# First attention of a two-layer block: queries and keys as float32r strips in TensorE row tiles

**Profiler page.** How to read it: one execution, slowest core, us unless ns; L and a number is a source line. 1 busy time by engine, 2 the same in 40 slices (tenths; PEclk the granted TensorE clock), 3 DMA queues, 4 the chain that set the end, 5 groups by cost and what they waited for, 6 DMA issues and landing times. The chain is left out here.

```text
span 1014.7 us, 18410 instructions
## 1 busy us (share of the span) xinstructions
PE 927.3 (91%) x6112; PEld 450.6 (44%) x6112; DVE 662.4 (65%) x1142; ACT 593.1 (58%) x1016; POOL 93.7 (9%) x147
## 2 busy tenths in 40 slices
PE   4378999999999999997899999749999999999998
PEld 2122222222222222222688888524545484454575
DVE  5476777777777777774575555625676648666533
ACT  2205777777777777777422222427787837877631
POOL 5200000000000000003011321101000000000000
PEclk9557999999999999999799999779999999999999
DMA  1554000000000000001200100094424241300001
GB/s 47 63 73 51 2 0 0 0 1 1 1 1 1 1 0 0 1 0 33 76 17 16 31 16 16 17 108 64 63 33 62 32 64 25 40 1 1 1 1 42
DMA packets 29571, 25.50 MB, mean 25 GB/s; under 512 B 3344, under 2 KB 29136, under 8 KB 29520
## 3 DMA queue, kind: packets, MB, share of 16 engines
q1 hardware_dynamic: 29520, 24.78, 16.2%
HBM read 6.22 MB, written 1.05 MB: 7 GB/s over the span
## 5 line engine op out<-in xcount | busy, mean ns | idle before, releaser
L579 DVE TENSOR_REDUCE tops<-pair 128x1024 f32 (+1 forms) x256 | 304.1, 1221 | 82.1 <-PE pair L345 81.1
L504 ACT ACTIVATE probs<-bank 128x512 f32<-128x512 f32 x496 | 276.9, 596 | 100.9 <-PE bank L358 96.1
L358 PE MATMUL bank<-arena,k_op 96*128 (+1 forms) x496 | 190.4, 387 | 12.6 <-DMA arena<-neg_t 6.8
L345 PE MATMUL pair<-k_op,arena 96*128 96x512 bf16 x512 | 181.3, 401 | 15.6 <-DMA arena<-parts 8.4
L1227 ACT ACTIVATE probs<-pair 128x1024 f32<-128x1024 f32 x192 | 147.5, 812 | 56.7 <-PE pair L1106 56.6
L1123 PE MATMUL bank<-probs,v_sb 128*64 128x512 f32 (+3 forms) x768 | 155.7, 489 | 0.1
L365 PE MATMUL bank<-probs,v_op 128*32 128x512 f32 x1024 | 137.9, 611 | 3.8 <-ACT probs L504 2.6
L358 PEld LDWEIGHTS bank<-arena,k_op 96*128 96x128 bf16 x496 | 48.0, 97 | 193.3 <-ACT probs L504 144.8
L1323 DVE TENSOR_SCALAR probs<-probs 128x1024 f32<-128x1024 f32 (+3 forms) x160 | 86.2, 539 | 32.9 <-ACT probs L1227 31.6
L1106 PE MATMUL pair<-arena 96*64 96x512 bf16 (+3 forms) x768 | 97.4, 334 | 8.2 <-DMA arena<-parts 4.8
L783 PE MATMUL pair<-x_parts,w_parts 128*128 128x512 f32 x384 | 98.8, 407 | 1.7 <-DVE work L866 1.2
(11 more groups left out here) (131 smaller groups left out, 756.0 us busy)
## 6 DMA issues: line engine op xcount, KB each, us to landing
arena<-parts SPq DMA_DIRECT2D x132, 128.0 KB, 4.9
x<-x_in SPq DMA_DIRECT2D x4, 256.0 KB, 3.3
w_up<-gate_w SPq DMA_DIRECT2D x8, 128.0 KB, 2.1
w_up<-up_w SPq DMA_DIRECT2D x8, 128.0 KB, 2.2
w_down<-down_w SPq DMA_DIRECT2D x8, 128.0 KB, 2.2
out<-x SPq DMA_DIRECT2D x4, 256.0 KB, 2.3
wv_sb<-wv SPq DMA_DIRECT2D x1, 512.0 KB, 4.1
wo_sb<-wo SPq DMA_DIRECT2D x1, 512.0 KB, 4.4
```

The lines of the kernel that those rows point to most:

```text
L345: mm = nc.tensor.matmul(pair_banks[i % 2][:, half, :], q_op[:, u, h, P * t:P * (t + 1)], k_op[:, bt * SEQ + half * CH:bt * SEQ + (half + 1 ...
L358: nc.tensor.matmul(score_bank(u, h), k_op[:, bt * SEQ + P * kt:bt * SEQ + P * (kt + 1)], q_op[:, u, h, :], start=True, stop=True).then_inc ...
L504: nc.scalar.activation(probs[:, 2 * (kt % 2) + h // 2, h % 2, :], score_bank(u, h), ACT.Exp, scale=SCALE0).then_inc(s_exp, 1)
L579: nc.vector.tensor_reduce(tops[:, u, i // HG, i % HG:i % HG + 1], pair_banks[i % 2][:, :, :], axis=AX.XY, op=ALU.max).then_inc(s_red, 1)
```

**Timings so far.**

- median of 3 executions: 1016.74 us (1015.3 to 1019.09)
- the profiled execution's own time: 1016.43 us
- span in its profile: 1014.7 us
- TensorE busy (PE): 927.3 us, 91%
- VectorE busy (DVE): 662.4 us, 65%
- ScalarE busy (ACT): 593.1 us, 58%
- GpSimd busy (POOL): 93.7 us, 9%

**Task.**

```python
def _L0_attn_ref(x, Wq, Wk, Wv):          # x is the layer norm of the (2, 1024, 128) input
    q = (x @ Wq.T).reshape(B, S, NH, DK).transpose(0, 2, 1, 3)
    k = x @ Wk.T
    v = x @ Wv.T
    dist = jnp.einsum('bhqd,bkd->bhqk', q, k) * scale
    dist = jax.nn.softmax(dist, axis=-1)
    att = jnp.einsum('bhqk,bkd->bhqd', dist, v)
    return att.transpose(0, 2, 1, 3).reshape(B, S, DIM_V)
```

**Change tried.** Queries and keys are split into two float32r parts (high and rest) by VectorE and GpSimd. A head's operand is a strip of 32 partitions: high times high, rest times high and high times rest fill 24 rows, and two more rows take the query's maximum in two parts. The weights are laid out so that the projection itself writes each head's strip three times; nothing is copied by DMA any more. Four heads lie in the four 32-row tiles of TensorE. One maximum step is now two heads against 512 keys, into the two halves of a pair of banks, and one reduction (same 128x1024 elements) gives two columns, so the halves of the keys are joined by one small maximum at the end. The maxima reach the strips by a transpose on TensorE and an addition of the whole 128x512 query tile on VectorE. Queries are projected a unit at a time, three units ahead, from ring buffers. The scores rotate through three banks, the value products run two steps behind, the residual addition goes to GpSimd, the layer norm's normalisation of two chunks does as well, and the loops over units are unrolled. The diff, cut:

```diff
-    q_op = arena[:, :].rearrange("r (u h n) -> r u h n", u=UNITS, h=HG)
-    k_op = sb("k_op", [STACK, TOKENS], BF16)
+    DEPTH = 4
+    probs = space[:, 0:DEPTH * HG * CH].rearrange("p (s h n) -> p s h n", s=DEPTH, h=HG)
+    Q_RING = 4
+    k_op = sb("k_op", [P, TOKENS], F32R)
+    q_op = sb("q_op", [P, Q_RING, CH], F32R)
+    MAXES = 2 * TPC * 2
+    EARLY = 8
+    Q_AHEAD = 3
+    LAG = 2
+    def maxima(u, kt):
+        ahead = [EARLY + 2 * kt + n for n in range(2)]
+        return [(u + 1 + i // MAXES, i % MAXES) for i in ahead if u + 1 + i // MAXES < UNITS]
+    score_tiles = [banks[0], banks[1], banks[3]]
...
         @block.tensor
+            def project_q(u, bank):
+                c, g = u // GROUPS, u % GROUPS
+                nc.tensor.matmul(bank[:, :], wq_sb[:, g, :], xnT[:, CH * c:CH * (c + 1)], start=True, stop=True).then_inc(s_qproj, 1)
+            def maximum(u, i):
+                half, t, hp = i // (2 * TPC), (i // 2) % TPC, i % 2
...
+                keys = SEQ * batch(u) + CH * half
+                for n in range(2):
+                    strip = slice(32 * (2 * hp + n), 32 * (2 * hp + n) + 3 * DH0)
+                    mm = nc.tensor.matmul(maximum_home[u, i][:, n, :], q_op[strip, u % Q_RING, P * t:P * (t + 1)],
+                                          k_op[strip, keys:keys + CH], start=True, stop=True)
+                mm.then_inc(s_mx, 1)
+            def scores(u, kt, h):
+                if score_freed[u, kt, h] is not None:
+                    pe.wait_ge(*score_freed[u, kt, h])
+                strip = slice(32 * h, 32 * h + 3 * DH0 + 2)
+                keys = SEQ * batch(u) + P * kt
+                nc.tensor.matmul(score_home[u, kt, h][:, :], k_op[strip, keys:keys + P], q_op[strip, u % Q_RING, :],
+                                 start=True, stop=True).then_inc(s_sc, 1)
+            def rows(u):
+                pe.wait_ge(s_tparts, u + 1)
+                pe.wait_ge(*row_freed[u])
                 for t in range(TPC):
+                    mm = nc.tensor.transpose(row_home[u][:, P * t:P * (t + 1)], top_wide[:, t, :], ident[:])
+                mm.then_inc(s_turn, 1)
...
+            for u in range(UNITS):
+                pe.wait_ge(s_full, u + 1)
                 for kt in range(KT):
+                    s = KT * u + kt
+                    for h in range(2):
+                        scores(u, kt, h)
+                    if s >= LAG:
+                        values(s - LAG)
+                    for h in range(2, HG):
+                        scores(u, kt, h)
+                    for v, i in maxima(u, kt):
+                        maximum(v, i)
+                    q = projects(u, kt)
+                    if q is not None:
+                        pe.wait_ge(*query_freed[q])
+                        project_q(q, query_home[q])
+                    if gives_outputs(u, kt):
                         outputs(u - 1)
+                    if gives_rows(u, kt):
+                        rows(u + 1)
...
         @block.vector
             def reduce(u, i):
+                nc.vector.tensor_reduce(tops[:, half, t, 2 * hp:2 * hp + 2], maximum_home[u, i][:, :, :], axis=AX.X,
                                         op=ALU.max).then_inc(s_red, 1)
                 if i == MAXES - 1:
+                    nc.vector.tensor_tensor(top[:], tops[:, 0, :, :], tops[:, 1, :, :], ALU.max).then_inc(s_top, 1)
+            def add_rows(u):
+                full = q_op[:, u % Q_RING, :]
+                dve.wait_ge(s_turn, u + 1)
+                nc.vector.tensor_tensor(full, row_home[u], full.bitcast(F32), ALU.add).then_inc(s_full, 1)
...
         @block.gpsimd
+            def split(raw, rest, target, done, count):
+                nc.gpsimd.tensor_tensor(pool_scaled, raw, wide(split_ops.factor[:, 0:1]), ALU.mult).then_inc(s_pool_scaled, 1)
+                nc.gpsimd.tensor_tensor(pool_excess, pool_scaled, raw, ALU.subtract).then_inc(s_pool_excess, 1)
+                nc.gpsimd.tensor_tensor(pool_rest, raw, wide(rest), ALU.mult).then_inc(s_pool_rest, 1)
+                nc.gpsimd.tensor_tensor(pool_high, pool_scaled, pool_excess, ALU.subtract).then_inc(s_pool_high, 1)
+                nc.gpsimd.tensor_tensor(target, pool_rest, pool_high, ALU.subtract).then_inc(done, 1)
...
         @block.sync
-                for n, (part, _) in enumerate(PRODUCTS0):
-                    sp.dma_start(q_rows[DH0 * n:DH0 * (n + 1), c, :], q_parts[:, c % 2, part, :]).then_inc(s_copied[c % 2], 16)
-                sp.dma_start(q_op[MROW:MROW + 3, u, :, :], neg_t[:, :]).then_inc(s_ndma, 16)
```

More of the change, by code:

```diff
@@ L39 @@
 STACK = 96
+STRIP = 32
 SCALE0 = float(1.0 / np.sqrt(DH0))
-PRODUCTS0 = [(n // 3, n % 3) for n in range(9)]
-MROW = DH0 * len(PRODUCTS0)
 EXPERTS, DFF0 = 8, 256
@@ L288, in first_attention, with piece @@
-    s_copied = [sem("s_copied0"), sem("s_copied1")]
-    COPIES = 16 * len(PRODUCTS0)
+    norm, next_norm = norms[0], norms[1]
+    space = arena[:, :].bitcast(F32)
+    def piece(n):
+        return space[:, CH * n:CH * (n + 1)]
+    DEPTH = 4
+    probs = space[:, 0:DEPTH * HG * CH].rearrange("p (s h n) -> p s h n", s=DEPTH, h=HG)
+    k_raw = [piece(16 + c) for c in range(CHUNKS)]
+    q_raw = [piece(20 + n) for n in range(2)]
+    pool_scaled, pool_excess, pool_high, pool_rest = (piece(22 + n) for n in range(4))
@@ new lines, in first_attention @@
+    dve_excess, dve_high = piece(26), piece(27)
+    pv_sb = piece(28)
+    Q_RING = 4
+    k_op = sb("k_op", [P, TOKENS], F32R)
+    q_op = sb("q_op", [P, Q_RING, CH], F32R)
+    v_op = sb("v_op", [P, TILES, 32])
+    wq_sb, wk_sb, wv_sb = sb("wq0_sb", [P, GROUPS, P]), sb("wk0_sb", [P, P]), sb("wv0_sb", [P, DH0])
+    marks = sb("marks0_sb", [P, 4])
+    Q_REST, K_REST, K_SIGN, K_ONE = (marks[:, n:n + 1] for n in range(4))
+    tops = sb("tops", [P, 2, TPC, HG])
+    top, top_scaled, top_excess = sb("top", [P, TPC, HG]), sb("top_scaled", [P, TPC, HG]), sb("top_excess", [P, TPC, HG])
@@ new lines, in first_attention @@
+    top_wide = piece(29).rearrange("p (t m) -> p t m", t=TPC)
+    top_part = [top_wide.rearrange("p t (h r) -> p t h r", h=HG)[:, :, :, 3 * DH0 + n] for n in range(2)]
+    recip = sb("recip", [P, TPC, HG])
+    ratio = sb("ratio", [P, TPC, HG, DH0])
+    s_const, s_wide = sem("s_const"), sem("s_wide")
+    s_kproj, s_kraw, s_k01, s_k23 = sem("s_kproj"), sem("s_kraw"), sem("s_k01"), sem("s_k23")
+    s_qproj, s_qraw, s_q0, s_q = sem("s_qproj"), sem("s_qraw"), sem("s_q0"), sem("s_q")
+    s_dve_excess, s_dve_high = sem("s_dve_excess"), sem("s_dve_high")
@@ new lines, in gives_rows @@
+    def gives_rows(u, kt):
+        return kt == 5 and u + 1 < UNITS
+    score_tiles = [banks[0], banks[1], banks[3]]
+    score_home, query_home, score_freed, query_freed = {}, {}, {}, {}
+    released = []
+    for u in range(UNITS):
+        for kt in range(KT):
+            for h in range(HG):
+                score_home[u, kt, h] = score_tiles[len(released) % 3]
+                score_freed[u, kt, h] = released[-3] if len(released) >= 3 else None
+                released.append((s_exp, u * EXPS + kt * HG + h + 1))
+            q = projects(u, kt)
+            if q is not None:
+                query_home[q] = score_tiles[len(released) % 3]
+                query_freed[q] = released[-3]
+                released.append((s_qraw, q + 1))
@@ new lines, in first_attention, with place_maximum, place_rows @@
+    maximum_home, output_home, maximum_freed, output_freed = {}, {}, {}, {}
+    row_home, row_freed = {}, {}
+    taken = []
+    def place_maximum(u, i):
+        maximum_home[u, i] = pair_banks[len(taken) % 2]
+        maximum_freed[u, i] = taken[-2] if len(taken) >= 2 else None
+        taken.append((s_red, u * MAXES + i + 1))
+    def place_rows(u):
+        row_home[u] = pair_banks[len(taken) % 2][:, 0, :]
+        row_freed[u] = taken[-2]
+        taken.append((s_full, u + 1))
+    for i in range(MAXES + EARLY):
+        place_maximum(i // MAXES, i % MAXES)
+        if i == FIRST_ROWS:
+            place_rows(0)
@@ new lines, in first_attention @@
+    for u in range(UNITS):
+        for kt in range(KT):
+            for v, i in maxima(u, kt):
+                place_maximum(v, i)
+            if gives_outputs(u, kt) and u < UNITS - 1:
+                output_home[u - 1] = pair_banks[len(taken) % 2][:, 0, :]
+                output_freed[u - 1] = taken[-2]
+                taken.append((s_ratio, u))
+            if gives_rows(u, kt):
+                place_rows(u + 1)
+    for n, u in enumerate((UNITS - 2, UNITS - 1)):
+        output_home[u] = pair_banks[n][:, 1, :]
+        output_freed[u] = (s_ratio, u)
@@ new lines, in first_attention, with _ @@
+    LN_RSTD = {(UNITS - 2, 7): 0, (UNITS - 1, 0): 1, (UNITS - 1, 1): 2}
+    LN_TURN = {(UNITS - 1, 2): 0, (UNITS - 1, 3): 1, (UNITS - 1, 6): 2}
+    with nc.Block() as block:
+        @block.sync
+        def _(sp):
+            for c in range(CHUNKS):
```

(215 more changed lines are left out.)

362 lines of the change are left out of this document (138 added, 224 removed).

**Outcome.** Slower: a run takes 10.5% more time than it did.

| | before | after |
|---|---|---|
| median of 4 executions | 1016.02 us | 1124.34 us |
| ratio, with its 95% interval | | 1.1051 (1.0986 to 1.1115) |
| span of the profiled execution | 1014.7 us | 1122.8 us |
| mean granted clock of TensorE over the span | 0.946 | 0.776 |
| first and last score matmul | 81.5 and 484.8 us | 52.9 and 592.9 us |

A forecast was written before the change was run, and what follows sets the result against it. TensorE in program order bounds the kernel before; with the change three engines stand close, a unit taking 22.4 us instead of 25. Units save 42 us, setup about 15, total 57: 960 us, range 935 to 1010.

The forecast's parts named there:

- the cost of TensorE: In the units: overlapping score and maximum matmuls take about half, transposes and query projection add 2.5 us, about 19 to 20 us a unit.
- The half clock: In the units: thin strips could leave TensorE's clock at half, worse than 1035 us; no chance of its own, slower 0.16.
- The overlap: On TensorE: if two heads in different row tiles overlap, a unit's 64 score and maximum matmuls take about half.
- A wait that the sum had only as a lump: In the units: three engines at about 19 to 21.3 us stand close together, so 22.4 us a unit with waits.
- The setup: Before the units: operand copies go, units begin near 60 us rather than 80, about 15 us more saved after slower GpSimd splits.
- The prices of the kept work: In the units: reductions stay at 16 x 1.22 = 19.5 us a unit, exponentials at 32 x 0.596 = 19.1 us.
- the added 128x512 addition: On VectorE in the units: about 0.69 us; with its small pieces VectorE needs about 21.3 us a unit.

**Why the prediction was wrong.**

- **The step that failed is the cost of TensorE, which was priced at full clock.** The prediction gave TensorE 19 to 20 us a unit (4 heads by 512 queries), since two heads in different row tiles overlap, and with waits a unit of 22.4 us in the place of 25. That takes the full clock for granted. Measured, a unit took 33.8 us, because the granted clock was 0.60 in the mean of the units and 0.50 for most of the time. The half clock was named, in half a sentence, and not priced or given a chance of its own. At half clock a unit takes some 37 us (an estimate: a unit has 32 exponentials, and 56 of them fell into 65 us at 0.50).
- **The main cause: score and maximum matmuls of 24 and 26 rows left TensorE at 1.2 GHz most of the time, although it was busy.** With the kernel before cut to 26 of its 96 rows, as many matmuls in the same order, TensorE was busy 100.00 of 100 us at a clock of 0.50 and the kernel took 1319.3 us; with 72 rows it took 1019.1 us, at 1.00. With the changed kernel's matmuls widened to all 128 rows by zeros, same sums, no overlap left, the clock was 1.00 and the time 1034.1 us in the place of 1124.3: widening gave back 90 of the 108 us. The other 18 are a unit of 27.8 us against 25.2 before, less a start that is 23.2 us earlier. The Trainium skill, "TensorE: Matmul & The Clock Gate", section "HAM oscillation — how this bites in real kernels", puts a half clock down to gaps in which TensorE idles; the kernel cut to 26 rows had no gap in its records from 100 to 700 us and ran at half clock all the same, and the measurement decides.
- **At full clock the change would have paid, by an estimate.** In the changed kernel the clock rose to 1.00 in a few stretches of the units, the first from 119 to 142 us, and fell again while TensorE went on with the same steps; no run shows what moves it. In that stretch TensorE was busy 18.4 of 23 us, about 19 us a unit, the 19 to 20 of the prediction. It shows what the change gives at full clock; the exponentials in it, by source line, with first and last start:

```profile
L540 ACT ACTIVATE arena<-bank x30: 591/597/627, 119.4 to 140.9; 128x512 f32<-128x512 f32 x30
```

Thirty of them began within 21.5 us, so 32, a unit, take about 23.7 us, against 25.2 before. An estimate from that: 52.9 + 16 x 23.7 + 529.9 = 962 us, close to the 960 predicted, but by luck: a unit is 1.3 us longer there than the 22.4 predicted, 21 us in all, and the earlier start gains 14 us more than the 15 predicted. No run held the clock there.
- **The overlap is real, and was right.** At full clock two thin scores took 0.50 us from start to modelled end, where one alone took 0.39 to 0.49 (last fence), and where two of 128 rows, one after the other, took 0.61 to 0.73. Two scores and the four maxima behind them took 0.74 us (137.27 to 138.01), and 1.65 with all 128 rows. (The Trainium skill, "TensorE: Matmul & The Clock Gate", "Part 3: Packing small matmuls — row/col tiling", says that matmuls in different row tiles run at once; the trace agrees, with these numbers.) But part of it is lost next to full matmuls: with the maxima alone at 128 rows, two pairs of thin scores saved 0.26 us a step, and the four maxima between them took 1.12 us in the place of 0.92, so a step was 2.97 us against 3.04. The timeline of the changed kernel, first at 1.2 GHz and then at 2.4, value products to value products 4.06 and 2.59 us:

```profile
248.99 1.94 PE L441 MATMUL bank<-arena,v_op 128*32 128x512 f32 x8
250.85 0.79 PE L432 MATMUL bank<-q_op,k_op 26*128 26x512 f32 x2
250.86 1.21 PE L423 MATMUL pair<-k_op,q_op 24*128 24x512 f32 x4
...
253.05 1.93 PE L441 MATMUL bank<-arena,v_op 128*32 128x512 f32 x8
```
```profile
135.29 0.63 PE L449 MATMUL pair<-ident,arena 128*128 128x128 f32 x4 [1.06 <-DVE tops L614]
135.84 0.50 PE L432 MATMUL bank<-q_op,k_op 26*128 26x512 f32 x2
136.28 1.06 PE L441 MATMUL bank<-arena,v_op 128*32 128x512 f32 x8
137.27 0.50 PE L432 MATMUL bank<-q_op,k_op 26*128 26x512 f32 x2
137.28 0.73 PE L423 MATMUL pair<-k_op,q_op 24*128 24x512 f32 x4
137.62 0.39 PE L432 MATMUL bank<-q_op,k_op 26*128 26x512 f32 x1
138.45 0.49 PE L432 MATMUL bank<-q_op,k_op 26*128 26x512 f32 x1 [0.44 <-ACT arena L540]
138.87 1.07 PE L441 MATMUL bank<-arena,v_op 128*32 128x512 f32 x8
```

- **A wait that the sum had only as a lump**: in the last fence the transposes wait 1.06 us, since their bank is one that VectorE is still reducing. With the matmuls at 128 rows this cost 0.94 us twice a unit; giving the transposes the score banks won 8 us (1034.1 to 1025.7), and the scores waited instead.
- **The setup was right in direction and undersized.** Predicted 15 us, from units that begin near 60 us and not 80; they began at 52.9 and not 81.5: 28.6 us. The operand copies by DMA are gone (DMA busy 0.57 from 50 to 75 us before, 0.11 after); no run takes them away alone, so that they are the reason is argued, not shown.
- **The prices of the kept work held**: reductions 1219 ns, exponentials 598, the added 128x512 addition 688 where 690 was taken. In the changed kernel neither VectorE nor ScalarE was the limit: in the units VectorE was busy 58 of 100 us and ScalarE 52.
- **What stays open**: whether the number of rows or the shape of the tile that a matmul takes sets the clock. In the kernel before, cut to 64 rows, it was 0.50 and cut to 72 it was 1.00: a step, where a clock that follows the number of rows was expected to lie in between. A change of tile between 64 and 72 rows would explain it, but no run shows the tile. Open as well is what lifts the clock for a while in the changed kernel.

**What to carry to other kernels.**

Before a contraction is thinned to pack heads into row tiles, price it at half clock as well as at full: the records' busy share doesn't tell which it will be (100% busy at 1.2 GHz here), and the granted clock of a trial run does. Zeros served to hold the clock here: 128 rows with zeros were 90 us faster than 24 and 26 rows that overlap. And take a bundle of changes apart: a third score bank in the kernel before, its loops unrolled, took 1000.9 us, 1.5% under the kernel before, while the bundle lost 10.5%.

**What the runs showed of the hardware that was not expected.**

- TensorE stayed at half clock for the whole of the units while it was never idle: windows from 100 to 700 us each 100.00 us busy at 0.50, in the kernel before cut to 26 rows.
- Added matmuls lowered the clock: in the changed kernel two of 26 rows a step brought the mean from 200 to 300 us from 0.62 to 0.50, two of 128 rows raised it to 0.74.
- With all 128 rows taken and three quarters of the key operand zero, the clock was 1.00 from 100 to 500 us, as with 96 rows full of data.
- Loading a float32r weight tile of 128 columns took 181 to 188 ns at full clock against 98 for bfloat16.
